# Four token ranges in place of three in a fused graph and expert layer: routing beside the expert stage, sums over heads as additions, reordered powers and gathers

## The chip, the cores and the metric

One core of one Trainium2 chip runs the whole kernel in one launch. The metric is the device time in microseconds, from start to end of one execution. All arithmetic is in float32.

## The reference

6250 tokens with 256 channels pass one layer. `x` is normalised; then

- a graph part: for each edge, the four heads' logits are a sum of one number of the target and one of the source, leaky ReLU and a softmax over the four heads follow, and the result of token n is the sum over the four heads of alpha(n, h) times the projected row of 64 channels, xt[col[n], h, :]. The same 64 numbers are added to each quarter of the row. Only the first 6250 edges are used;
- a mixing part: linear attention over all tokens (a softmax of the keys over the tokens, a context matrix of 8 heads), times a sigmoid gate from a small two-layer network, then a projection;
- both are added to `x`. The new rows are normalised again, a router (256 x 8) picks the two best of 8 experts for each token, each expert normalises, scales, multiplies by 256 x 1024, applies GELU and multiplies by 1024 x 256, and the two results are added with the weights of the router.

Only the chosen 2 of 8 experts are computed for a token: 12500 pairs of token and expert.

## The kernel before

Tokens lie in 49 tiles of 128. SBUF holds the new rows `xe`, the keys, and `xT`. The stages follow each other:

1. up to 96 us: statistics and projections of each tile; tables for the graph part go to HBM;
2. to 149 us: the keys and their maximum over all tokens (VectorE, L932). GpSimd meanwhile gathers the rows of the graph part from HBM, two indirect DMAs a tile (L466, L469), five tiles a batch, into a ring of two batches;
3. to 195 us: exponents and the context matrix;
4. the **unit stage**, to 339 us. `UNITS` are 14 groups of 4 or 3 tiles in turn. TensorE runs gate(u), mixed(u) and proj(u-1) (L1410); VectorE gated(u), then the new rows of unit u-1 (L1002), their variance (L1008 to L1011), and in between the graph batches: head_logits, head_mix (L894: a product with alpha over all heads, L906, then a reduce over the heads, L908) and add_rows (L922). ScalarE sums the squares (L695) and writes normalised rows (L704). GpSimd raises the variances to the power -0.5 (L421), which scaled2(u) on VectorE waits for. SP stores the new rows (L315) and the normalised rows `x4p` (L342);
5. the **expert stage**, to the end: 105 tiles of 128 pairs, sorted by expert.

**Routing.** The tokens are cut into three ranges of 11, 14 and 24 tiles (`RANGES`). For each, VectorE picks the experts (choose, L1024), TensorE counts positions (counted, L1395), VectorE computes the slots (place, L1064) and the list of tiles of this range (tiles, L1096), and GpSimd scatters two records per tile of tokens to `slots` in HBM (L484), each an indirect DMA. When all of a range are in, the whole table is fetched back (load_slots, L487). Tiles 0 to 13 of the expert stage hold pairs of range 0 only, tiles 14 to 41 of ranges 0 and 1, the rest all. `PLACED = {7: 0, 10: 1}` says that ranges 0 and 1 are placed at units 7 and 10; range 2 is chosen, counted and placed in the first tiles of the expert stage.

**An expert tile t.** GpSimd reads the list and gathers 128 rows of `x4p` (gather, L508, issue at L514). SP stores them to `regroup` (L290) and loads them back in another order (L299), fetches the expert's w1, 1 MB, into one of two buffers (L281), and does this in one fixed order, step_w: fetch of tile s+2, load of s+3, store of s+4. VectorE transposes in blocks (turn, L1173), ScalarE scales (rows, L734), TensorE runs hidden(t), 64 matmuls recorded as 32 rows with their loads (L1428), ScalarE applies GELU (L743), TensorE runs second(t-1) (L1439), VectorE adds the bias (L1157) and weights the result (L1161), and GpSimd copies the row numbers (where, L520) and adds to the output by an indirect DMA (add, L529), each after the one before has landed (L527).

**The hand-over** sets the order around the change. GpSimd's queue, between unit 7 and the expert stage:

```
AHEAD = [(7, 0), (8, 4), (9, 9), (10, 14), (11, 20), (11, 22)]
for units, upto in AHEAD:
    inverse_spreads2(units)      # powers of all units below
    scatter(done, upto)
...
inverse_spreads2(12)
load_slots(0)
```

Then come gather(0), the power of unit 12, gather(1), the power of unit 13 and four scatters. On SP the stores and loads of tiles 0 and 1 stand in the last step of the unit loop (u = NU + 1, L335), after the normalised rows of unit 12. TensorE starts hidden(0) once all new rows are there (L1443) and ScalarE's rows(0) is done.

Of the kernel before, what the change touches and what calls it, by code (L numbers as in the profile page):

```python
# [31 lines left out]
RANGES = [(0, 11), (11, 25), (25, NT)]  # L32
LISTS = [14, 28, FT - 42]
LAT = [0, 14, 42, FT]
COLS = NE * NT + 1
assert all(128 * k <= 2 * P * b - NE * (P - 1) + P - 1 for k, (_, b) in zip(LAT[1:3], RANGES))


def gps_layer(nc, x, edges, wk, wqT, wv, wgnn, attn, wproj, bproj, vecs, wg1, bg1, wg2,
# [7 lines left out]
    with ExitStack() as ctx:  # L47
# [84 lines left out]
        w1_tile = (GM[:, :, :].rearrange("p t c -> p (t c)")[:, 0:2048], X[:, 5400:5400 + NK * HID])  # L132
# [19 lines left out]
        ge, gd = (xtake(JM * NE)[0:1, :] for _ in range(2))  # L152
# [4 lines left out]
        tab = [X[:, TABAT + 2 * COLS * j:TABAT + 2 * COLS * (j + 1)] for j in range(3)]  # L157
        tab_i = [a.bitcast(i32) for a in tab]
        W1B = 5400
# [7 lines left out]
        def sems(prefix, names):  # L167
# [18 lines left out]
        g_al, g_lk, g_mx, g_sub, g_exp, g_sum, g_inv, g_alpha, g_prod, g_mix, g_addx, g_addl = sems(  # L186
            "g", "al lk mx sub exp sum inv alpha prod mix addx addl")
# [6 lines left out]
        l_tab, l_br = sems("l", "tab0 tab1 tab2"), sems("l", "br")[0]  # L194
# [42 lines left out]
        PLACED = {7: 0, 10: 1}  # L237
# [4 lines left out]
        def pairs(engine, a, b, step):  # L242
            with engine.Fori(a // 2, b // 2) as i:
                step(2 * i, 0, i)
                step(2 * i + 1, 1, i)

        @block.sync
        def _(sp):
# [53 lines left out]
            for u in range(NU + 2):  # L302
                if u < NU:
# [47 lines left out]
            step_w(0, 0, 0)  # L351
            step_w(1, 1, 0)
            pairs(sp, 2, LAT[1] - 2, step_w)
            sp.wait_ge(s_list, 2)
            pairs(sp, LAT[1] - 2, LAT[2] - 2, step_w)
            sp.wait_ge(s_list, 3)
            pairs(sp, LAT[2] - 2, FT - 5, step_w)
# [12 lines left out]
        def _(pool):  # L370
# [1153 lines left out]
```

## Time and profile before

| | |
|---|---|
| median of 3 runs | 1117.17 us (1116.6 to 1117.95) |
| the profiled execution | 1117.7 us |
| its span, first to last instruction | 1115.9 us |
| mean granted TensorE clock | 0.973 |
| busy in the span: PE, PEld, ACT, DVE, POOL | 1049.8, 912.0, 486.8, 368.8, 593.1 us |
| DMA moved | 213.16 MB |

PE is TensorE's matmuls, PEld its weight loads, DVE is VectorE, ACT ScalarE, POOL GpSimd, SP the engine that issues most DMAs. A row of a timeline has the start in us, the duration in us, the engine, the line and the operation, what it writes and reads, how many instructions are merged in it, and in brackets the engine's idle time ahead of it with what ended it. "SPq" rows are issues of DMAs, not their transfers.

### The profile page before, as it was taken

How to read it: one execution, taken by the hardware profiler on the slowest of the kernel's cores; microseconds unless marked ns; L12 is line 12 of the kernel's file. 1: busy time of each engine (PE TensorE's matmuls, PEld its weight loads, DVE VectorE, ACT ScalarE, POOL GpSimd, SP SyncE). 2: the span in 40 equal slices, each digit the busy share in tenths (PEclk: the TensorE clock that was granted, in tenths of full speed). 3: DMA queues.
4: the chain of work that ended last, by engine and by line, in shares of the span. 5: the costliest groups of instructions: out<-in, count | busy, mean ns of one | idle time of the engine just before them, and what ended most of it. 6: DMA issues, size and time to landing. Idle time of an engine off the chain costs nothing.

```text
span 1115.9 us, 25078 instructions
## 1 busy us (share of the span) xinstructions
PE 1049.8 (94%) x6224; PEld 912.0 (82%) x6225; DVE 368.8 (33%) x1043; ACT 486.8 (44%) x1416; POOL 593.1 (53%) x687
## 2 busy tenths in 40 slices
PE   7999979997792999999999999999999999999996
PEld 5667858554452998999999999999999999999995
DVE  4562686668952431111111111111111111111111
ACT  2656631243453544444444444444444444444441
POOL 2655777684555676777765444444443444444432
PEclk9999989998986999999999999999999999999999
DMA  9333122464357777777788877777777777777772
GB/s 284 102 92 101 54 55 56 133 214 143 124 170 266 209 194 229 226 230 230 223 230 236 234 225 224 224 224 224 223 224 225 223 224 224 223 223 222 224 208 43
DMA packets 150631, 213.16 MB, mean 191 GB/s; under 512 B 77120, under 2 KB 130368, under 8 KB 136000
## 3 DMA queue, kind: packets, MB, share of 16 engines
q1 hardware_dynamic: 121888, 176.26, 49.9%
q0 software_dynamic: 27456, 36.39, 15.0%
q10 hardware_dynamic: 1248, 0.08, 0.1%
q8 instruction: 14, 0.23, 0.1%
q14 instruction: 25, 0.20, 0.1%
HBM read 164.01 MB, written 48.66 MB: 191 GB/s over the span
## 4 chain that ended last, share of the span: by engine, by line
PE 64%; POOL 10%; DMA 9%; issue 7%; DVE 5%; POOLq 1%; ACT 1%; DVEq 0%; SPq 0%; ACTq 0%
PE bank L1428 23%; PE bank L1439 22%; PE bank L1219 11%; DMA rows_out<-RING,GM 5%; PE bank L1340 4%; POOL slots L484 4%; POOL RING L514 2%; PE bank L1351 1%; POOL rows_out L529 1%; POOL RING L466 1%; POOL RING L469 1%; PE bank L1214 1%; POOLq L506 1%; DMA X<-slots 1%; DMA regroup<-RING 1%
## 5 line engine op out<-in xcount | busy, mean ns | idle before, releaser
L743 ACT ACTIVATE HGT<-bank,GM 128x128 f32<-128x128 f32 x840 | 228.0, 383 | 364.6 <-PE bank L1428 364.6
L1439 PE MATMUL bank<-KX,HGT 128*128 x1680 | 379.9, 379 | 0.2 <-ACT HGT L743 0.2
L1439 PEld LDWEIGHTS bank<-KX,HGT 128*128 128x128 f32 x1680 | 311.6, 190 | 38.1 <-issue 0.4
L529 POOL DMA_INDIRECT rows_out<-RING,GM x105 | 167.9, 1599 | 263.7 <-DMA rows_out<-RING,GM 233.8
L1428 PE MATMUL bank<-RING,GM 128*128 128x128 f32 x1696 | 200.5, 277 | 22.4 <-ACT RING L734 20.0
L1428 PEld LDWEIGHTS bank<-RING,GM 128*128 128x128 f32 x1696 | 198.9, 194 | 27.2 <-issue 24.9
L1428 PEld LDWEIGHTS bank<-RING,X 128*128 128x128 f32 x1664 | 193.8, 192 | 3.7 <-issue 1.2
L1428 PE MATMUL bank<-RING,X 128*128 128x128 f32 x1664 | 194.3, 275 | 0.8 <-issue 0.8
L1157 DVE TENSOR_TENSOR RING<-bank,X 128x256 f32<-128x256 f32 x105 | 44.6, 425 | 373.7 <-issue 244.0
L514 POOL DMA_INDIRECT RING<-x4p,GM x105 | 104.8, 999 | 88.4 <-POOL GM L511 75.4
L734 ACT ACTIVATE RING<-RING,GM 128x128 f32<-128x128 f32 x210 | 108.1, 637 | 50.7 <-DVE RING L1173 50.6
L484 POOL DMA_INDIRECT slots<-KX x98 | 97.6, 996 | 28.9 <-issue 25.0
L1173 DVE STREAM_TRANSPOSE RING<-RING 128x256 f32<-128x256 f32 x105 | 46.6, 444 | 134.5 <-DMA RING<-regroup 133.5
L520 POOL COPY GM<-X 128x1 int32 x105 | 81.8, 779 | 0.0
L1161 DVE TENSOR_SCALAR RING<-RING,X 128x256 f32<-128x256 f32 x105 | 37.9, 361 | 102.3 <-DVE RING L1157 95.2
L1219 PE MATMUL bank<-wa,KX 128*128 128x373 f32 x196 | 68.7, 490 | 0.0
L466 POOL DMA_INDIRECT RING<-xt_table,edges_i x49 | 55.6, 1135 | 23.9 <-issue 13.9
L469 POOL DMA_INDIRECT RING<-al_table,edges_i x49 | 52.6, 1074 | 14.9 <-issue 14.9
L1219 PE MATMUL bank<-KX 128*128 128x512 f32 (+2 forms) x116 | 53.3, 608 | 6.5 <-DVE X L1069 3.4
L695 ACT ACTIVATE KX<-X 128x256 f32<-128x256 f32 x49 | 24.4, 499 | 72.7 <-DVE X L1002 72.7
L1219 PEld LDWEIGHTS bank<-KX 128*128 128x128 f32 x116 | 23.8, 219 | 34.5 <-issue 20.7
L1219 PEld LDWEIGHTS bank<-wa,KX 128*128 128x128 f32 x196 | 36.2, 197 | 18.1 <-issue 1.7
(230 smaller groups left out, 898.4 us busy)
## 6 DMA issues: line engine op xcount, KB each, us to landing
GM<-w_in SPq DMA_DIRECT2D x53, 1024.0 KB
X<-w_in SPq DMA_DIRECT2D x52, 1024.0 KB
regroup<-RING SPq DMA_DIRECT2D x105, 128.0 KB
RING<-regroup SPq DMA_DIRECT2D x105, 128.0 KB
KX<-w_in SPq DMA_DIRECT2D x8, 1024.0 KB, 5.8
xt_table<-KX SPq DMA_DIRECT2D x7, 1036.0 KB, 4.5
X<-x_in SPq DMA_DIRECT2D x6, 896.0 KB, 11.0
rows_out<-X SPq DMA_DIRECT2D x7, 512.0 KB, 3.0
```

What stands on the lines that cost most here:

```text
L466: nc.gpsimd.indirect_dma_start(out=ring[:, s, 0:ROW], out_offset=None, in_=xt_table, in_offset=bass.IndirectOffsetOnAxis(ap=edges_i[:, 2 * ...
L469: nc.gpsimd.indirect_dma_start(out=ring[:, s, ROW:TAB], out_offset=None, in_=al_table, in_offset=bass.IndirectOffsetOnAxis(ap=edges_i[:, 2 ...
L484: nc.gpsimd.indirect_dma_start(out=slots[:, :], out_offset=bass.IndirectOffsetOnAxis(ap=slot_i[:, t, k:k + 1], axis=0), in_=pay[:, t, k, : ...
L514: nc.gpsimd.indirect_dma_start(out=xs[:, u, :], out_offset=None, in_=x4p[0:(RANGES[r][1] * P if r < 2 else NP + P), :], in_offset=bass.Ind ...
L520: nc.gpsimd.tensor_copy(idx[:, 2 + u:3 + u], tab_i[r][:, ds(tile_of(t), 1)]).then_inc(f_si, 1)
L529: nc.gpsimd.indirect_dma_start(out=out, out_offset=bass.IndirectOffsetOnAxis(ap=idx[:, 2 + u:3 + u], axis=0), in_=yw[:, u, :], in_offset=N ...
L734: last = nc.scalar.activation(dst, src, ACT.Identity, scale=flng_sb[:, ds(e + k * NE, 1)], bias=flnb_sb[:, ds(e + k * NE, 1)])
L743: last = nc.scalar.activation(hidT[:, u, c * P:(c + 1) * P], bank[4 + 2 * u + c // HC][:, ds(c % HC * P, P)], ACT.Gelu, bias=b1_sb[:, ds(e ...
L1173: nc.vector.transpose(xq[:, u, :], xr[:, u, :]).then_inc(f_x, 1)
L1219: mm = nc.tensor.matmul(out, lhs(k), rhs(k), start=(k == 0), stop=(k == NK - 1))
L1428: mm = nc.tensor.matmul(bank[4 + 2 * u + c // HC][:, c % HC * P:(c % HC + 1) * P], w1_tile[u][:, k * HID + c * P:k * HID + (c + 1) * P], x ...
L1439: mm = nc.tensor.matmul(bank[1 + u][:, 0:C], hidT[:, u, c * P:(c + 1) * P], w2_all[:, ds(e * (2 * HC * C) + c * C, C)], start=(c == 0), st ...
```

## The change

- `RANGES` become four: 7, 11, 14 and 17 tiles; the lists hold 6, 22, 28 and 49 expert tiles. The fourth table moves w1's second buffer and b2 in `X` from column 5400 to 6200, so SP's loads of b2 and w1 wait for the rows of units up to tile 39 instead of 35. The second scratch row of tiles() goes.
- Choosing, placing and listing are timed apart: range 0 is chosen at the end of unit 5, counted and placed at 6, listed at 9; range 1 at 10, 11 and 12. Ranges 2 and 3 are routed beside the expert stage: choose before result(1) and result(8), counted before hidden(3) and hidden(10), place before result(3) and result(10), tiles before result(4) and result(11), odds on ScalarE before its steps 3 and 10.
- The reduce over heads becomes two additions.
- GpSimd: at most five scatters stand between two powers in the unit stage; gathers 0 and 1 stand ahead of the power of unit 10, the powers of units 11 and 12 ahead of three and four scatters each, the power of unit 13 behind gather(3). The scatters of range 1 (22) are finished within the first six gathers, eight of them after gather(5), and its table is fetched before tile 6 is gathered. Then each step is add(t-6), gather(t), and from t = 9 two scatters.
- The copy of the row numbers moves from GpSimd (where) to VectorE (in result).
- SP stores and loads tiles 0 and 1 at u = NU, ahead of the last new rows; VectorE's turn(0) and ScalarE's rows(0) move into the unit loop, too.
- Steps 0 to 13 of the expert stage are written out; the hardware loops begin at 14.

```diff
-RANGES = [(0, 11), (11, 25), (25, NT)]
-LISTS = [14, 28, FT - 42]
-LAT = [0, 14, 42, FT]
+RANGES = [(0, 7), (7, 18), (18, 32), (32, NT)]
+LAT = [0, 6, 28, 56, FT]
...
-        PLACED = {7: 0, 10: 1}
+        CHOSEN, PLACED, LISTED = {5: 0, 10: 1}, {6: 0, 11: 1}, {9: 0, 12: 1}
...
+        def steps(engine, a, b, step, at):
+            marks = sorted({a, b, *(t for t in at if a < t < b)})
+            for lo, hi in zip(marks, marks[1:]):
+                if lo in at:
+                    at[lo]()
+                if lo < 14:
+                    for t in range(lo, hi):
+                        step(t, t % 2, t // 2)
+                else:
+                    pairs(engine, lo, hi, step)
...
             for u in range(NU + 2):
+                if u == NU:
+                    for t in range(2):
+                        store(t, t, 0)
+                        load(t, t, 0)
...
                 if u == 13:
                     for j in range(2):
-                        sp.wait_ge(b_outd[j], 16 * 5)
-                    sp.wait_ge(b_xf, 35)
+                        sp.wait_ge(b_outd[j], stored(39, j))
+                    sp.wait_ge(b_xf, 39)
...
-                if u == NU + 1:
-                    for t in range(2):
-                        store(t, t, 0)
-                        load(t, t, 0)
...
-            AHEAD = [(7, 0), (8, 4), (9, 9), (10, 14), (11, 20), (11, 22)]
-            done = 0
-            for units, upto in AHEAD:
+            for units, upto in ((6, 4), (7, 9), (8, 14)):
                 inverse_spreads2(units)
-                scatter(done, upto)
-                done = upto
+                scatter({4: 0, 9: 4, 14: 9}[upto], upto)
+            inverse_spreads2(9)
             for j in range(2):
-                pool.wait_ge(b_outd[j], stored(21, j))
-            pool.wait_ge(b_xf, 21)
-            inverse_spreads2(12)
+                pool.wait_ge(b_outd[j], stored(18, j))
+            pool.wait_ge(b_xf, 18)
             load_slots(0)
+            inverse_spreads2(10)
...
-            FILL = {0: (13, 0), 1: (14, 4), 3: (14, 6), 5: (14, 4)}
+            FILL = {1: ((11, 3), (12, 3), (13, 4)), 3: ((14, 4),), 5: ((14, 8),)}
             for t in range(6):
                 gather(t, t % 2, t // 2, 0)
...
-            where(0, 0, 0)
             for j in range(2):
                 pool.wait_ge(b_outd[j], 16 * (NU // 2))
-            for t in range(6, LAT[2] + 6):
+            pool.wait_ge(b_xf, NT)
+            load_slots(1)
+            for t in range(6, 46):
+                add(t - 6, t % 2)
                 enter(t)
                 gather(t, t % 2, t // 2, list_of(t))
-                add(t - 6, t % 2)
-                where(t - 5, 1 - t % 2, list_of(t - 5))
-                r = 1 if done < 2 * RANGES[1][1] else 2
-                more = min(2 * RANGES[r][1] - done, 3 if r == 1 else 2)
+                r = 2 if done < 2 * RANGES[2][1] else 3
+                more = min(2 * RANGES[r][1] - done, 2 if t >= 9 else 0)
...
-                nc.vector.tensor_reduce(GM[:, a:e, :], ring[:, s:s + n, 0:HG * HW].rearrange("p t (h c) -> p t c h", h=HG), AX.X, ALU.add).then_inc(g_mix, 1)
+                nc.vector.tensor_tensor(rows4[:, :, 0:2, :], rows4[:, :, 0:2, :], rows4[:, :, 2:4, :], ALU.add).then_inc(g_half, 1)
+                dve.wait_ge(g_half, b + 1)
+                nc.vector.tensor_tensor(GM[:, a:e, :], rows4[:, :, 0, :], rows4[:, :, 1, :], ALU.add).then_inc(g_mix, 1)
...
                 dve.wait_ge(f_y1, t + 1)
                 if not (isinstance(t, int) and t < 2):
                     dve.wait_ge(f_add, 16 * t - 16)
+                nc.vector.tensor_copy(idx[:, 2 + u:3 + u], tab_i[r][:, ds(w_of(t), 1)]).then_inc(f_si, 1)
...
-            turn(0, 0, 0)
-            turn(1, 1, 0)
-            choose(2)
-            turn(2, 0, 1)
-            turn(3, 1, 1)
...
+            for t in range(1, 4):
+                turn(t, t % 2, t // 2)
...
+            steps(dve, 0, FT - 5, both, {0: lambda: enter(0), 1: lambda: choose(2), 3: lambda: place(2), 4: lambda: tiles(2),
+                                         8: lambda: choose(3), 10: lambda: place(3), 11: lambda: tiles(3), 14: lambda: None,
+                                         **{LAT[r]: (lambda r=r: enter(r)) for r in range(1, END + 1)}})
...
             second(0, 0)
-            counted(2)
...
+            steps(pe, 2, FT - 1, step, {3: lambda: counted(2), 10: lambda: counted(3), 14: lambda: None,
+                                        **{LAT[r] - 2: (lambda r=r: pe.wait_ge(s_list, r + 1)) for r in range(1, END + 1)}})
```

## Rows read from the trace of the kernel before

**Rows 1.** The page, part 2: TensorE's busy tenths in 40 slices of 27.9 us.

```profile
PE   7999979997792999999999999999999999999996
```

**Rows 2.** The windows: stretch, length, busy us of each engine, clock, DMA share, GB/s.

```profile
340.00:354.00 14.00, 0.00 (x0) 0.00 (x0) 2.38 (x12) 5.13 (x13) 7.26 (x8) 0.59 0.99 364
...
602.00:1102.00 500.00, 499.18 (x3410) 470.01 (x3410) 85.44 (x212) 216.09 (x708) 204.06 (x278) 1.00 0.77 220
```

**Rows 3.** TensorE's timeline in the unit stage and at the first expert matmul.

```profile
238.65 2.85 PE L1219 MATMUL bank<-KX 128*128 128x384 f32 x8
...
257.36 4.37 PE L1219 MATMUL bank<-KX 128*128 128x384 f32 x8 [2.57 <-DVE KX L993]
...
304.51 0.77 PE L1401 MATMUL bank<-X,KX 128*128 128x112 f32 x2 [6.75 <-DVE KX L993]
...
358.99 5.66 PE L1428 MATMUL bank<-RING,GM 128*128 128x128 f32 x32 [19.95 <-ACT RING L734]
```

**Rows 4.** TensorE's timeline in the expert stage: hidden(2), hidden(34) and hidden(104).

```profile
373.29 3.82 PE L1428 MATMUL bank<-RING,GM 128*128 128x128 f32 x32
...
602.91 3.83 PE L1428 MATMUL bank<-RING,GM 128*128 128x128 f32 x32 [0.82 <-DMA GM<-w_in]
...
1094.88 3.73 PE L1428 MATMUL bank<-RING,GM 128*128 128x128 f32 x32
```

**Rows 5.** The timelines of VectorE and GpSimd while batch 6 is mixed.

```profile
215.91 1.68 DVE L906 TENSOR_TENSOR RING<-RING,lg 128x1460 f32<-128x1460 f32 x1
...
216.05 2.36 POOL L466 DMA_INDIRECT RING<-xt_table,edges_i  x1 [0.30 <-issue]
...
217.63 2.64 DVE L908 TENSOR_REDUCE GM<-RING 128x365 f32<-128x1460 f32 x1
...
218.72 0.94 POOL L469 DMA_INDIRECT RING<-al_table,edges_i  x1 [0.30 <-issue]
```

**Rows 6.** VectorE's timeline, choose(1): its first and its last of 15 rows.

```profile
299.28 0.27 DVE L1045 TENSOR_TENSOR KX<-KX 128x112 f32<-128x112 f32 x1
...
303.48 0.39 DVE L1061 TENSOR_TENSOR_SCAN X<-HGS,X 128x112 f32<-128x112 f32 x1
```

**Rows 7.** SP's timeline at the hand-over: unit 12's rows, tile 0's store and load.

```profile
337.19 0.38 SPq L315 DMA_DIRECT2D rows_out<-X  x1
...
352.17 0.51 SPq L290 DMA_DIRECT2D regroup<-RING  x1
355.06 0.33 SPq L299 DMA_DIRECT2D RING<-regroup  x1
```

**Rows 8.** The timeline, tile 4 from gather to turn; tile 5's store and load.

```profile
369.63 1.00 POOL L514 DMA_INDIRECT RING<-x4p,GM  x1 [0.81 <-POOL GM L511]
...
375.64 0.67 SPq L290 DMA_DIRECT2D regroup<-RING  x1
...
379.81 0.45 DVE L1173 STREAM_TRANSPOSE RING<-RING 128x256 f32<-128x256 f32 x1 [5.01 <-DMA RING<-regroup]
...
380.42 0.32 SPq L299 DMA_DIRECT2D RING<-regroup  x1
```

**Rows 9.** The timeline around the fetch of the second table, with hidden(11).

```profile
417.13 0.97 POOL L484 DMA_INDIRECT slots<-KX  x1 [0.30 <-issue]
...
426.86 1.02 POOL L484 DMA_INDIRECT slots<-KX  x1 [3.59 <-DMA X<-slots]
...
430.16 1.01 POOL L514 DMA_INDIRECT RING<-x4p,GM  x1 [0.82 <-POOL GM L511]
...
439.45 3.81 PE L1428 MATMUL bank<-RING,X 128*128 128x128 f32 x32 [0.80 <-issue]
```

**Rows 10.** VectorE's timeline in the undisturbed stage: turn(36).

```profile
607.59 0.45 DVE L1173 STREAM_TRANSPOSE RING<-RING 128x256 f32<-128x256 f32 x1 [1.21 <-DMA RING<-regroup]
```

**Rows 11.** VectorE's timeline, the weighting of the last tile.

```profile
1107.48 0.35 DVE L1161 TENSOR_SCALAR RING<-RING,X 128x256 f32<-128x256 f32 x1 [0.76 <-DVE RING L1157]
```

More of the change, by code:

```diff
@@ L151, in gps_layer @@
         JM = max(LISTS)
-        ge, gd = (xtake(JM * NE)[0:1, :] for _ in range(2))
+        ge = HGS[:, :, :].rearrange("p u c -> p (u c)")[0:1, NE * NT:NE * NT + JM * NE]
         ev, cv = (xtake(JM)[0:1, :] for _ in range(2))
@@ L706, in norms, with rows, expert @@
                                          scale=rs2[:, t, 1:2], bias=nb[:, t:t + 1]).then_inc(b_xf, 1)
+            def rows(t, u, e):
+                act.wait_ge(f_x, t + 1)
+                if not (isinstance(t, int) and t < 2):
+                    act.wait_ge(f_h, t - 1)
+                for k in range(NK):
+                    src = xq[:, u, :].rearrange("p (i h b) -> p h i b", i=4, h=NK)[:, k]
+                    dst = xsT[:, u, k * P:(k + 1) * P].rearrange("p (b i) -> p i b", i=4)
+                    last = nc.scalar.activation(dst, src, ACT.Identity, scale=flng_sb[:, ds(e + k * NE, 1)],
+                                                bias=flnb_sb[:, ds(e + k * NE, 1)])
+                last.then_inc(f_xe, 1)
+            def expert(t):
+                return act.value_load(te[0:1, ds(t, 1)], min_val=0, max_val=NE - 1)
             def odds(r):
@@ L725, in _ @@
                     odds(PLACED[u])
-            def rows(t, u, e):
-                act.wait_ge(f_x, t + 1)
-                if not (isinstance(t, int) and t < 2):
-                    act.wait_ge(f_h, t - 1)
-                for k in range(NK):
-                    src = xq[:, u, :].rearrange("p (i h b) -> p h i b", i=4, h=NK)[:, k]
-                    dst = xsT[:, u, k * P:(k + 1) * P].rearrange("p (b i) -> p i b", i=4)
-                    last = nc.scalar.activation(dst, src, ACT.Identity, scale=flng_sb[:, ds(e + k * NE, 1)],
-                                                bias=flnb_sb[:, ds(e + k * NE, 1)])
-                last.then_inc(f_xe, 1)
+                if u == NU:
+                    act.wait_ge(l_f, 3 * 16)
+                    act.wait_ge(s_list, 1)
+                    rows(0, 0, expert(0))
             def gelu(t, u, e):
@@ L745, in gelu @@
                 last.then_inc(f_ge, 1)
-            def expert(t):
-                return act.value_load(te[0:1, ds(t, 1)], min_val=0, max_val=NE - 1)
             def step_f(t, u, last=False):
@@ L1021, in scaled2, with turn @@
                                                op0=ALU.mult, op1=ALU.mult).then_inc(b_nb, 1)
+            def turn(t, u, h):
+                dve.wait_ge(f_ld[u], 16 * h + 16)
+                if not (isinstance(t, int) and t < 2):
+                    dve.wait_ge(f_xe, t - 1)
+                nc.vector.transpose(xq[:, u, :], xr[:, u, :]).then_inc(f_x, 1)
             def choose(r):
@@ L1146, in _ @@
                     place(PLACED[u])
-                    tiles(PLACED[u])
-                if u + 1 in PLACED:
-                    choose(PLACED[u + 1])
+                if u in LISTED:
+                    tiles(LISTED[u])
+                if u in CHOSEN:
+                    choose(CHOSEN[u])
+                if u == NU:
+                    turn(0, 0, 0)
             dve.wait_ge(l_b2, 16)
```

119 lines of the change are left out of this document (40 added, 79 removed).

## The prediction

> **What bounds the kernel now.** I read the page first [rows 1]: of its 40 slices TensorE (PE) leaves only the thirteenth nearly empty. The windows [rows 2] show two regimes: from 602 on TensorE is busy for 499.2 of 500 us, so nothing beside it can gain there; from 340 to 354 it has 0.00 while the DMA engines are 0.99 busy. TensorE's own timeline gives the rest [rows 3]. In the unit stage (201 to 339) it has five waits, from 2.57 us for the first to 6.75 for the fourth, 15.7 in sum, and behind them it runs at the lower clock: a mixed() of three tiles takes 4.37 us behind the first, 2.85 where nothing stood before it. I count 8.6 us of such loss. Then 19.95 us stand before the first expert matmul at 358.99. In the expert stage a tile costs (1094.88 - 602.91)/70 = 7.03 us, and from 373.29 to 602.91, 32 tiles or 224.9 us, 4.7 us are lost [rows 4]. So some 24 + 20 + 4.7 us are there to win, all by when tiles are ready, and each new wait of TensorE costs its length.
>
> **The sums over heads.** The reduce takes 2.64 us, the product of 1460 elements before it 1.68 [rows 5], or 1.15 ns an element. Two additions, of 730 and 365 elements, are then 0.92 + 0.54 = 1.5 us: 1.15 less, ten times. One of the ten stands on the chain, in batch 1, ahead of the last key maxima: -1.1. Against it: a gather of GpSimd that starts while VectorE multiplies two tiles of SBUF takes 2.36 us, one under the reduce 0.94 [rows 5]. The additions read two, so batch 0's hold up the gathers of batch 1 by up to 1.46, and these are on the same chain: +1.4. I take +0.3, bounds -1.1 and +1.4. The Trainium skill ("GPSIMD Engine Reference", Specifications) says that the two engines contend where a VectorE instruction has two SBUF inputs. By that rule, with which the trace agrees, the additions give back what they save here; without it the term would be -1.1.
>
> **The unit stage.** Range 0 (7 tiles) is chosen at unit 5, placed at 6 and listed at 9; range 1 (11 tiles) at 10, 11 and 12. choose() takes 4.6 us for 14 tiles [rows 6], so about 5.2 for 7 tiles with the six set-up operations of range 0, and 4.2 for 11. Now it starts for range 0 at 260.7, a unit later than in the change; there it follows the mix of batch 8, which ended at 256.6 and ends 2.3 sooner with two shorter mixes: 254.4 to 259.6. counted(0) waits for it and the first gated(6), 260.3, and TensorE is free from 253.2: a wait of 7.1, with 5 us of low clock behind it, as behind the 6.75. mixed(11) waits 2.7 behind the last additions and tiles(0), counted(1) 1.7 behind choose(1), mixed(12) 1.3 behind place(1). The sum is 12.8 + 5.0 = 17.8 against 24.3: -6.5, bounds -3 and -10. The powers stand behind fewer scatters, so the last wait goes. So unit 12's rows go out at 331.0 instead of 337.19 [rows 7], the 0.3 above included.
>
> **To the first expert matmul.** That takes 21.8 us now from the store of unit 12: gather(0) is ahead of this unit's power in GpSimd's queue, and SP's store for tile 0 (352.17) is behind the last rows; from its load (355.06) to the matmul it is 3.93 [rows 3, 7]. The change gathers tiles 0 and 1 near 309 and puts their stores and loads first at unit 14, so SP comes to the first one 5.8 us after unit 12's. But on SP's queue b2, two tiles of w1 (1.05 MB each) and 0.39 MB of rows are under way then: 3.54 MB at 364 GB/s [rows 2] are 9.7 us. 2.5 to the issue of b2, 9.7, 2.2 for the store itself and 3.93 make 18.3: -3.5, bounds -9.2 and 0. A store of 128 KB behind one fetch of w1 took 4.8 us until its load could go, one with a free queue 2.9 [rows 7, 8]. The Trainium skill ("DMA: Bandwidth & Descriptors", Queues, rings and completion order) says that a DMA engine consumes the descriptors of a ring in order. By that rule the store waits out the whole backlog, as summed; without it the sum would be 5.7 us less. The first expert matmul so comes at 349.3, 9.7 early.
>
> **Choosing range 2.** Before, choose(2) ran while VectorE waited for tiles, and hidden(3) began 21.4 us after hidden(0). Now it comes after turn(4), and counted(2) stands ahead of hidden(3). The chain: store 0 landed 345.4; gathers 2 and 3 at 347.4 and 349.4; the power of unit 13, now behind gather(3), done 351.8; three norms and their store 354.3; store(2) landed 356.9; gather(4) 358.0; turn(4) 10.2 later, as now (369.63 to 379.81 [rows 8]), 368.2; then 0.45, choose 4.55 and counted 1.3: hidden(3) at 374.5, 25.2 after hidden(0). That is +3.8, bounds +2 and +5.
>
> **The second list** begins with tile 6. gather(5) at 360.3, then eight scatters of 1.27 us, the last at 370.5; from a last scatter until the table is there 9.7 us [rows 9]; 2 more to gather(6): 382.2. In SP's queue the fetch of w1 for tile 5 stands behind the store of tile 6: from gather to matmul 9.3 us [rows 9]. So hidden(5) comes at 391.5 and was due at 388.6: +2.9, bounds 0 and +6. The 4.7 that TensorE loses now between 373 and 603 go with the old lists; about one wait like the 0.82 [rows 4] stays, as GpSimd still stops for two later tables: -3.9.
>
> **Choosing range 3.** counted(3) adds 1.3 us to TensorE's queue. In the undisturbed stage turn(t+4) comes 4.7 us after second(t) ends (602.91 to 607.59 [rows 4, 10]); with 0.45 for it and 5.1 for choose(3) of 17 tiles that is 10.2, and TensorE is there after 7.03: a wait of 3.2. From the late gather(6) on, place(2), tiles(2) and the results between them can push it to 5.9. I take the middle, 4.5, so +5.8, bounds +1.3 and +7.2. Three waits of some 3 to 4 us bring the low clock, but behind the first two the chain doesn't end on TensorE: +1.1, bounds 0 and +5.
>
> **Copies moved.** 105 copies of 0.78 us leave GpSimd for VectorE, which is idle 5 us of each tile: nothing in the middle. In the tail result() gets a second register load and a copy; the one there now takes 0.76 [rows 11]: +0.8, bounds 0.1 and 1. If VectorE's idle time weren't there, it would cost 0.9 a tile. Gathers now wait behind add(t-6), i.e. for result(t-6); they have some 4 us to spare in the undisturbed stage. ScalarE's two table loads for each odds() lie in its idle half.
>
> **Sum:** +0.3 - 6.5 - 3.5 + 3.8 + 2.9 - 3.9 + 5.8 + 1.1 + 0.8 = +0.8. The profiled execution took 1117.7 (span 1115.9 and 1.8 around it), 0.5 over the median of the runs shown: 1118.5 against it, 1118.0 as a median.
>
> **Rivals.** (1) The store of tile 0 is served beside the backlog, and the load goes out 8.7 after unit 12's store, not 14.4. All up to counted(3) hangs on it: 5.7 less, 1112.3. For it: one fetch in front cost only 1.9 more. Against: the engines are 0.99 busy. (2) SP isn't held by gather(6), as the table of range 1 lands sooner: the 2.9 and the 1.1 go, 1114.0. For it: GpSimd has some 6 us idle before store 0 lands. Against: the eight scatters stand behind gather(5) in its queue. (3) Slower: choose(3) is late by its whole chain. The wait is 5.9, and behind it TensorE loses 4.9 to the clock, as behind the 6.75 [rows 3], not 1.1: +1.4 + 3.8, 1123.2. It decides once the wait passes 5 us. For it: place(2), tiles(2) and two results are ahead of add(4), and that is ahead of gather(10). Against: if GpSimd has caught up by tile 11, the wait is 3.2.
>
> **Chances.** Forecast 0.34, (1) 0.18, (2) 0.16, (3) 0.32. A measurement of this kernel tells 0.2%, 2.2 us, from no change: faster 0.34, same 0.34, slower 0.32. As the signs are mixed, the range takes in all cases, 1109.5 to 1124.5; the likeliest one's own is 1115.5 to 1119.5.
>
> **What would show it.** The first expert matmul near 349; SP's load of tile 0 some 8 us behind its store (under 4 makes (1) right); in the expert stage a TensorE wait of 3 to 5 us ahead of the counts of range 2 and of range 3, and one near 389 that w1 releases; GpSimd's gathers stretched while the additions run. I am wrong if the matmul comes after 353 or before 345, or if no wait stands before counted(3).

## The result and the profile after

The changed kernel takes **1147.57 us** (median of 4 runs, 1142.91 to 1150.65) where the kernel before takes 1117.56 (4 runs beside it): a ratio of 1.026, 95% interval 1.024 to 1.028. The forecast was 1118.0, range 1109.5 to 1124.5. It is 30 us slower than forecast, far outside the range. The profiled execution took 1146.58 us, with a span of 1144.8. A run over 1.5% above the fastest of its kernel (one of e17, 1120.44 us) is in no median or ratio below.

The page after, part 2 and part 4: TensorE's busy tenths and granted clock in 40 slices of 28.6 us, and the chain that ended last.

```profile
PE   7999889979867898999999999999999999999996
...
PEclk9999989998877898999999999999999999999998
...
PE 51%; DMA 19%; POOL 9%; issue 9%; DVE 7%; DVEq 2%; SPq 1%; POOLq 1%; ACT 1%; ACTq 0%
```

The slices look much as in [rows 1]: a loss of half a us in a slice of 28.6 doesn't show there. The chain does show it: before, part 4 of the page had 64% TensorE and 9% DMA; now it is 51% and 19%. So look at windows with decimals, and at the timeline. The windows of after, the stretch of the expert stage (columns as in [rows 2]):

```profile
620.00:1120.00 500.00, 491.36 (x3327) 458.24 (x3326) 96.10 (x278) 218.04 (x691) 197.56 (x210) 1.00 0.74 220
```

TensorE is idle for 8.6 of 500 us; it was 0.8 in [rows 2]. The clock is 1.00 and the DMA share lower than before (0.74 against 0.77), so TensorE is not slower: it waits for something that comes late. TensorE's timeline of after, from the first expert matmul to hidden(3), then the count of range 3, hidden(34), hidden(40) and hidden(104) (columns: start, duration, engine, line, operation, number, and in brackets the idle time before and what ended it):

```profile
350.56 6.14 PE L1421 MATMUL bank<-RING,GM 128*128 128x128 f32 x32 [17.95 <-ACT RING L716]
...
364.87 3.81 PE L1421 MATMUL bank<-RING,GM 128*128 128x128 f32 x32 [0.70 <-issue]
368.51 3.62 PE L1432 MATMUL bank<-KX,HGT 128*128 x16
377.68 0.77 PE L1394 MATMUL bank<-X,KX 128*128 128x112 f32 x2 [5.55 <-DVE X L1064]
...
436.28 0.82 PE L1394 MATMUL bank<-X,KX 128*128 128x136 f32 x2 [5.62 <-DVE X L1064]
...
617.58 3.83 PE L1421 MATMUL bank<-RING,GM 128*128 128x128 f32 x32 [0.55 <-DMA GM<-w_in]
...
663.60 3.83 PE L1421 MATMUL bank<-RING,GM 128*128 128x128 f32 x32 [2.67 <-DMA GM<-w_in]
...
1123.12 3.73 PE L1421 MATMUL bank<-RING,GM 128*128 128x128 f32 x32
```

Set beside [rows 4], this is a ledger. hidden(2) comes at 364.87 instead of 373.29, 8.4 us early (forecast 9.7, for hidden(0)). From hidden(2) to hidden(34) it takes 252.7 us where it was 229.6: 23.1 more. From hidden(34) to hidden(104) it takes 505.5 where it was 492.0, which is 70 times 7.03: 13.5 more, in a stage that ran without any loss. -8.4 + 23.1 + 13.5 = 28.2. (With the one order of e1 below put right, 9.8 of the 23.1 stay, from the counts of ranges 2 and 3, and none of the 13.5.)

**One late tile, followed back.** hidden(40) at 663.60 waited 2.67 us for the expert's weights. These are the rows of GpSimd (gather L519, addition L531, table load L496) and SP (store L303, load L312, fetch of the weights L294) of the same profile ahead of it:

```profile
641.09 0.57 POOL L496 DMA_DIRECT2D X<-slots  x1 [4.92 <-DMA slots<-KX]
641.99 1.60 POOL L531 DMA_INDIRECT rows_out<-RING,GM  x1 [0.32 <-issue]
...
644.63 1.01 POOL L519 DMA_INDIRECT RING<-x4p,GM  x1 [0.84 <-POOL GM L516]
647.94 1.59 POOL L531 DMA_INDIRECT rows_out<-RING,GM  x1 [2.29 <-DMA rows_out<-RING,GM]
...
650.56 1.01 POOL L519 DMA_INDIRECT RING<-x4p,GM  x1 [0.83 <-DVE RING L1168]
...
655.10 0.37 SPq L303 DMA_DIRECT2D regroup<-RING  x1
656.92 0.36 SPq L294 DMA_DIRECT2D GM<-w_in  x1
```

It begins with the table of the last list (range 3): GpSimd stops 4.92 us until its scatters have landed, and the addition of tile 34 (641.99) is late by that. The addition of tile 35 (647.94) waits for the addition of tile 34 to land. Only then does the gather of tile 41 go (650.56). SP's store of tile 41 (655.10) waits for that gather, and the fetch of the weights of **tile 40** stands behind it in SP's queue (656.92), though its buffer has been free since hidden(38) ended near 650. This fetch takes 663.60 - 656.92 = 6.7 us to the matmul that waits for it. So an addition that lands late delays, beside the rows of the gather behind it, the weights of the tile ahead of that gather. Over tiles 50 to 99 (starts in the timelines, mean of 50) the gather goes out 20.8 us ahead of its hidden() instead of 27.3, and the fetch 7.1 instead of 9.5. What a fetch needs is not one number. The view of its line (L294, 440 to 960 us) has from issue to landing:

```profile
DMA to landing us min/median/max: 4.7/5.2/7.4
```

Before, the lead was 9.5 in every tile from 50 to 99 (9.45 to 9.49), over all of these. In after it swings between 4.8 and 9.5 around its mean of 7.1, so a slow landing or a late issue costs TensorE something, and nothing gives it back.

### The profile page after: what moved, and what is told of

Read it like the earlier page. It is cut to its first block, busy times and chain, and to the rows that moved or that the text cites. A ratio compares the mean times of both kernels' runs of the same rounds, so it can differ in the third digit from the quotient of the medians.

```text
span 1144.8 us, 24936 instructions
## 1 busy us (share of the span) xinstructions
PE 1061.4 (93%) x6234; PEld 916.1 (80%) x6235; DVE 382.3 (33%) x1209; ACT 497.7 (43%) x1419; POOL 578.8 (51%) x584
## 4 chain that ended last, share of the span: by engine, by line
PE 51%; DMA 19%; POOL 9%; issue 9%; DVE 7%; DVEq 2%; SPq 1%; POOLq 1%; ACT 1%; ACTq 0%
PE bank L1421 19%; PE bank L1432 18%; PE bank L1212 11%; DMA rows_out<-RING,GM 5%; DMA RING<-x4p,GM 4%; DMA RING<-regroup 3%; POOL RING L473 3%; POOL RING L476 3%; DMA regroup<-RING 2%; DMA GM<-w_in 2%; PE bank L1344 1%; POOL slots L491 1%; DVEq L1174 1%; PE bank L1207 1%; POOL GM L516 1%
## 5 line engine op out<-in xcount | busy, mean ns | idle before, releaser
L531 POOL DMA_INDIRECT rows_out<-RING,GM x105 | 167.7, 1597 | 300.3 <-DVE RING L1168 165.0
L1421 PE MATMUL bank<-RING,GM 128*128 128x128 f32 x1696 | 202.8, 279 | 26.3 <-ACT RING L716 17.9
L1421 PE MATMUL bank<-RING,X 128*128 128x128 f32 x1664 | 198.1, 278 | 7.9 <-issue 7.7
L519 POOL DMA_INDIRECT RING<-x4p,GM x105 | 106.1, 1011 | 90.4 <-POOL GM L516 77.9
L516 POOL COPY GM<-X 128x1 int32 x105 | 77.3, 737 | 11.9 <-DMA regroup<-RING 9.2
L1168 DVE TENSOR_SCALAR RING<-RING,X 128x256 f32<-128x256 f32 x105 | 38.1, 363 | 63.8 <-issue 63.8
L1167 DVE COPY GM<-X 128x1 int32 x105 | 16.2, 154 | 98.1 <-DVE RING L1163 70.2
```

Source lines behind the costliest of these rows:

```text
L516: nc.gpsimd.tensor_copy(idx[:, u:u + 1], tab_i[r][:, ds(tile_of(t), 1)]).then_inc(f_gi, 1)
L519: nc.gpsimd.indirect_dma_start(out=xs[:, u, :], out_offset=None, in_=x4p[0:(RANGES[r][1] * P if r < END else NP + P), :], in_offset=bass.I ...
L531: nc.gpsimd.indirect_dma_start(out=out, out_offset=bass.IndirectOffsetOnAxis(ap=idx[:, 2 + u:3 + u], axis=0), in_=yw[:, u, :], in_offset=N ...
L1421: mm = nc.tensor.matmul(bank[4 + 2 * u + c // HC][:, c % HC * P:(c % HC + 1) * P], w1_tile[u][:, k * HID + c * P:k * HID + (c + 1) * P], x ...
```

## The experiments

In all diffs a minus is the changed kernel's line unless another is named. The ratio is always to the kernel before, run beside on the same chip (medians 1118.32, 1118.93 and 1118.6 us in the three groups of experiments: e1 to e3 and e8; e11 to e14; e4, e6, e16 and e17). The kernel after was not run beside them: a difference to its 1147.57 carries the 0.8 to 1.4 us by which these medians differ from the 1117.56 beside it.

### The order of gather and addition, and the copy

e1_gather_first turns one order back, in the loops from tile 6 on:

```
-                add(t - 6, t % 2)
                 enter(t)
                 gather(t, t % 2, t // 2, list_of(t))
+                add(t - 6, t % 2)
...
-                    add(t - 6, u)
                     gather(t, u, i, r)
+                    add(t - 6, u)
```

> The kernel after with one order turned back: from tile 6 on, GpSimd issues the gather of tile t ahead of the addition of tile t-6, as in the kernel before; the copy of the row numbers stays on VectorE. Theory (the gather behind the addition takes the lead of the transfers): hidden(81) stands 28.2 us behind before in the kernel after, hidden(18) only 6.9, so 21 us were lost in between; they come back, and the time is 1147.6 - 21 = about 1126 (1122 to 1131); gathers start more than 25 us ahead of their tile's first matmul in the steady stage instead of 18 to 21, and the waits of TensorE from tile 18 to 81 are gone. Rival 1 (the copy of row numbers on VectorE makes result() and so the addition late): nothing changes, 1145 to 1150. Rival 2 (the four ranges and their two counts, 5.55 and 5.62 us of waiting, set a lag that the rest only carries on): 1145 to 1150 as well.

Measured: **1115.67 us** (1114.05 to 1121.25), ratio 0.9991 [0.9973, 1.0009]. 31.9 us are gone with one order (30 by the ratios), more than the 21 expected (5 of them are taken up under "What stays open"). The mean lead of the gathers over tiles 50 to 99 is 27.4 us.

e2_copy_on_gpsimd keeps the addition first and gives the copy back to GpSimd:

```
-                nc.vector.tensor_copy(idx[:, 2 + u:3 + u], tab_i[r][:, ds(w_of(t), 1)]).then_inc(f_si, 1)
...
                 add(t - 6, t % 2)
                 enter(t)
                 gather(t, t % 2, t // 2, list_of(t))
+                where(t - 5, 1 - t % 2, list_of(t - 5))
...
```

> The kernel after with the copy of the row numbers back on GpSimd (behind the gather) and the addition still ahead of the gather. Theory (order of gather and addition): GpSimd has a copy more per tile and the gather is as late as in the kernel after, so 1145 to 1151, the gathers' lead 18 to 21 us. Rival 1 (the copy on VectorE is the cause): the 21 us come back, 1124 to 1130. Rival 2 (the ranges): 1145 to 1150.

Measured: 1137.38 us (1129.94 to 1143.53), ratio 1.0183 [1.0117, 1.025]. Neither side's number: most of the loss stays, but the median is below what the theory gave. The four runs fall in two pairs, 1129.9 and 1131.3, and 1143.5 twice; the profile is of the faster pair. A mean gather lead of 20.6 us, as in the kernel after, goes with it.

e3_both_back has both edits turned back, so GpSimd's step is gather, addition, where, as before.

> The kernel after with GpSimd's step wholly as before: gather, addition, copy of the row numbers. Theory: as with the gather ahead alone, 1122 to 1131, and within 2 us of that run (result() is 0.75 us shorter at the end). If the two edits only hurt together or each hurts a part, this run is more than 4 us faster than the one with the gather ahead alone. Rival 2 (the ranges): 1145 to 1150.

Measured: **1112.02 us** (1110.24 to 1119.06), ratio 0.9953 [0.9933, 0.9974]. With the step of before, the rest of the change is 0.5% faster than before. That is 3.7 us less than with the copy on VectorE, at the edge of what these runs tell apart, and between the 2 and 4 us that the expectation had set as its marks. Both runs are below the 1122 to 1131 expected.

e8_before_add_first is the kernel before with that one order turned:

```
+                add(t - 6, t % 2)
                 enter(t)
                 gather(t, t % 2, t // 2, list_of(t))
-                add(t - 6, t % 2)
                 where(t - 5, 1 - t % 2, list_of(t - 5))
...
+                add(t - 6, u)
                 gather(t, u, i, 2)
-                add(t - 6, u)
```

> The kernel before with that one order turned: from tile 6 on the addition of tile t-6 ahead of the gather of tile t, nothing else changed. Theory: the lead of the gathers falls from 27.4 us to about 20, TensorE meets late weights and rows here and there, and the time is 1117.5 + 15 to 25 = 1132 to 1143. Rival 1 and rival 2 (copy on VectorE, ranges): 1116 to 1119, since neither is in this kernel.

Measured: **1133.78 us** (1127.64 to 1141.36), ratio 1.0119 [1.0059, 1.0178]. So the order alone, with no range, copy or addition of the change, costs 15.5 us, by the interval 6.6 to 19.9. Here too the runs fall in two pairs, 1127.6 and 1127.9, and 1139.7 and 1141.4, and the profile is of the slower one. The windows of e1 from 440 to 960 us (length, busy us of TensorE, its loads, VectorE, ScalarE and GpSimd, clock, DMA share, GB/s):

```profile
440.00:960.00 520.00, 520.00 (x3554) 489.40 (x3553) 106.65 (x331) 227.43 (x740) 257.28 (x274) 1.00 0.78 225
```

The same stretch of e2:

```profile
440.00:960.00 520.00, 510.52 (x3458) 474.33 (x3457) 97.50 (x251) 228.34 (x726) 266.71 (x338) 1.00 0.75 219
```

Of e8:

```profile
440.00:960.00 520.00, 503.08 (x3407) 467.49 (x3407) 87.96 (x213) 224.66 (x710) 261.33 (x333) 1.00 0.76 218
```

And of the kernel after:

```profile
440.00:960.00 520.00, 504.43 (x3397) 467.44 (x3396) 105.48 (x315) 224.21 (x708) 250.21 (x265) 1.00 0.73 213
```

TensorE's idle time is 520 less the second number: 0.0, 9.5, 16.9 and 15.6 us. It is there in all three kernels with the addition first, with either routing and with the copy on either engine, and in none of this comparison with the gather first (0.0 in e3 too, 1.0 before). The size goes with which pair was profiled: 9.5 in e2 in its faster, 16.9 in e8 in its slower. What GpSimd waited for ahead of its additions in the same stretch (us, times) tells the same. After:

```profile
  DMA rows_out<-RING,GM: 86.0, 29
  DVE RING L1168: 80.1, 25
```

And e1, where the wait for the result (L1168) is down to 12.9 us:

```profile
  DMA rows_out<-RING,GM: 80.1, 26
  DMA regroup<-RING: 72.1, 22
...
  DVE RING L1168: 12.9, 5
```

The 72.1 us that the view puts down to `regroup` are a wait for the addition before, too: add() waits for nothing else but its result, and that had been ready for 1.1 us or more each time. So GpSimd waits about as long in both, some 190 and 180 us in all, and in e1 up to 152 of them are for the addition before to land. In e1 the gather has gone out by then; in after it stands behind.

### By which way the late gather reaches TensorE

e14_fetch_from_scalar leaves the addition first and takes the fetch of the weights out of SP's queue:

```
             def step_w(s, u, h):
-                fetch_w1(s + 2, u)
...
             def gelu(t, u, e, fetch=True):
                 act.wait_ge(f_h, t + 1)
+                if fetch:
+                    e2 = act.value_load(te[0:1, ds(t + 2, 1)], min_val=0, max_val=NE - 1)
+                    act.dma_start(w1_tile[u], w1[:, ds(e2 * (NK * HID), NK * HID)]).then_inc(f_w1[u], 16)
...
```

> The kernel after, the addition still ahead of the gather; from tile 2 on the expert's first weights are fetched from ScalarE's queue, as soon as hidden(t-2) is done, instead of from SP's queue behind the store of tile t-1. It asks how the shorter lead of the gather reaches TensorE. Reading 1 (by SP's queue: a store that waits for a late gather holds the fetch of the weights behind it; the rows themselves come in time): TensorE's waits in the expert stage go, and most of the 21 us come back: 1126 to 1133. Reading 2 (the gathered rows are late themselves, or the DMA engines are short of time): 1142 to 1150, and the waits stand as they are. In both the gathers' lead stays near 20 us.

Measured: **1130.34 us** (1128.43 to 1139.01), ratio 1.0127 [1.0087, 1.0167]: reading 1. TensorE's idle time from 440 to 960 is 4.4 us instead of 15.6, and the list of its waits there (engine, line, releaser, us, times, longest) has changed its releaser. In after these are the weights, of the odd tiles ("issue"; in the seven longest of the eight the matmul starts 0.09 us behind the landing of its fetch) and of the even ones:

```profile
PE bank L1421 <- issue: 7.7, 8, 2.1
PE bank L1421 <- DMA GM<-w_in: 7.4, 8, 2.7
```

In e14 it is ScalarE's rows:

```profile
PE bank L1423 <- ACT RING L713: 3.9, 6, 1.2
```

In this stretch 11.2 of the 15.6 us went by the weights, and what is left is put down to the rows themselves. Over the whole stage the share is smaller: from hidden(2) to hidden(104) e14 takes 745.2 us, against 758.3 in after and 731.3 in e1, so half of the 27 us is back. Another 6.0 us of the gain stand ahead of hidden(0) (344.58), where the edit changes nothing (see "What stays open"). The mean lead of the gathers is 18.0 us.

### The ranges' counts and the hand-over

e6_counts_later is the kernel after, with the counts of ranges 2 and 3 and what follows them one tile later:

```
-{3: lambda: counted(2), 10: lambda: counted(3), ...
+{4: lambda: (pe.wait_ge(s_list, 2), counted(2)), 11: lambda: counted(3), ...
```

> The kernel after, its order of addition and gather kept, with the counts of ranges 2 and 3 one tile later on TensorE. It has waits of 5.55 and 5.62 us ahead of them, each with slow matmuls behind. If these waits were a loss of their own, beside that of the late gathers, 5 to 12 us go: 1136 to 1143. If the gathers behind the additions set the pace from tile 6 on, whatever the ranges do (the kernel before with this order alone lost 23.5 us in its profile), the idle time of TensorE between 440 and 960 us stays above 12 us (15.6 in the kernel after), and the time never comes near 1117.

Measured: 1135.5 us (1134.34 to 1139.02), ratio 1.016 [1.0143, 1.0178]. Both waits ahead of the counts are gone, 12 us with them (some 5 of these stand in the profile ahead of hidden(0), see "What stays open"), a wait of 3.96 us comes up at hidden(5), and 16.9 us of idle time from 440 to 960 stay. The ranges' counts are a loss of their own, and not the cause of the steady one.

e12_counts_later is the same edit on e3:

> The kernel with GpSimd's step wholly as before (1112.0 us), and the counts of ranges 2 and 3 on TensorE one tile later, ahead of hidden(4) and hidden(11) instead of hidden(3) and hidden(10); the placing, the odds and the lists move one tile too. In its profile TensorE waits 5.88 us ahead of the first count, takes 6.48 us for the next hidden() instead of 3.73, and waits 1.17 us ahead of the second. Theory: VectorE's choice is done by then and both waits go, with the slow matmuls behind them: 1112.0 - 5.9 - 2.7 - 1.2 = about 1102 (1101 to 1107). Rival (the wait only moves: the choice stands behind result() of VectorE, or the place, later now, makes the scatters and the list of range 2 late): 1109 to 1114.

Measured: 1107.9 us (1107.13 to 1110.78), ratio 0.9905 [0.9881, 0.9929]; 4.1 us less than e3, where 9.8 were expected, and in neither side's range. Its timeline of TensorE at the count of range 2 says why:

```profile
374.35 0.37 PE L1408 MATMUL bank<-X,KX 128*128 128x112 f32 x2
...
375.38 3.82 PE L1435 MATMUL bank<-RING,GM 128*128 128x128 f32 x32
379.03 3.62 PE L1446 MATMUL bank<-KX,HGT 128*128 x16
386.82 6.20 PE L1435 MATMUL bank<-RING,X 128*128 128x128 f32 x32 [4.17 <-issue]
```

No wait stands before the count, but hidden(5) waits 4.17 us, and takes 6.20 instead of 3.73. This is the wait for the second list that the prediction had put at hidden(5). In the kernel after it lay under the longer wait ahead of the count of range 2.

e13_early_stores, on e3, puts the stores and loads of tiles 0 and 1 ahead of SP's fetches of biases and weights:

```
-                if u == NU:
-                    for t in range(2):
-                        store(t, t, 0)
-                        load(t, t, 0)
...
+                if u == 12:
+                    store(0, 0, 0)
+                    store(1, 1, 0)
                 if u == 13:
+                    load(0, 0, 0)
+                    load(1, 1, 0)
```

> The kernel with GpSimd's step wholly as before (1112.0 us), and SP's stores of tiles 0 and 1 issued in unit 12, their loads in unit 13, ahead of the fetches of the expert's biases and first weights instead of behind them. In its profile hidden(0) starts after a wait of 17.90 us that ScalarE's rows(0) ended, and in the kernel after the first store took 10.0 us behind the fetches. Theory (the transfer of the rows is late only because it queues behind those fetches): hidden(0) starts 3 to 6 us sooner, and the time is 1106 to 1110. Rival (the first weights, 1 MB each, land no sooner, so that hidden(0) waits for them instead): 1111 to 1113, the wait then ended by a DMA.

Measured: 1108.65 us (1105.91 to 1111.45), ratio 0.9907 [0.9882, 0.9932]. The first expert matmul comes at 339.64, 4.6 us sooner than in e3 (344.24), and the time is in the theory's range; but the wait is now the weights', as the rival said:

```profile
339.64 5.23 PE L1436 MATMUL bank<-RING,GM 128*128 128x128 f32 x32 [10.57 <-DMA GM<-w_in]
```

e11_all has both edits:

> Both of the other two together, on the kernel with GpSimd's step wholly as before: counts one tile later and stores of tiles 0 and 1 ahead of the fetches. If both theories hold they add up, at most, to 1112.0 - 9.8 - 5 = 1097; 1097 to 1104. If hidden(0) only comes sooner to wait longer for the count behind it, the two overlap: 1103 to 1109. If neither does anything, 1110 to 1114.

Measured: **1104.66 us** (1100.77 to 1105.91), ratio 0.9871 [0.9847, 0.9895], with e17 the fastest version here, 1.3% under the kernel before. The upper reading (they overlap) has it.

e16_all_fetch_scalar adds the fetch from ScalarE's queue, as in e14:

> The kernel with all of the good parts (1104.7 us: gather first, copy on GpSimd, counts one tile later, first stores early), and the expert's first weights from tile 2 on fetched from ScalarE's queue. In its profile hidden(5) waits 4.52 us and starts slowly (5.44 us instead of 3.73), and SP's fetch for it is issued at 373.76, behind the store of tile 6 (372.48), which waits for gather(6). Theory: that is the same holding up by SP's queue as in the steady stage; the fetch goes out some 8 us sooner and the wait is gone: 1104.7 - 4.5 - 1.7 = 1098.5 (1097 to 1101). Rival (the rows of tile 5 or 6 are late as well, or the DMA issues on ScalarE delay its gelus): 1102 to 1107.

Measured: 1111.24 us (1106.87 to 1122.62), ratio 0.9944 [0.9919, 0.9969]: the theory **fails**, and the time is above the rival's 1102 to 1107, too. Its waits of TensorE from 340 on:

```profile
PE bank L1438 <- DMA GM<-w_in: 10.4, 1, 10.4
PE bank L1438 <- ACT RING L729: 6.2, 5, 1.9
```

hidden(5) no longer waits, but ScalarE's rows are late five times, 6.2 us in all where e11 has 0.3, and 3.6 us of waits ahead of the counts are back. Between the two profiles lie 10.1 us (between the medians 6.6), of which 3.7 stand ahead of hidden(0) (340.52 against 336.84), where the two kernels are equal. The weights (1 MB) are now issued ahead of rows (128 KB) that they used to follow. That their bytes held up the rows is a reading of this list, and wasn't tried by itself.

e17_first_weights_early also fetches tile 0's weights in unit 12:

```
                     store(1, 1, 0)
+                    sp.wait_ge(g_addl, NB)
+                    sp.wait_ge(s_list, 1)
+                    fetch_w1(0, 0)
```

> The same, and the first weights of tile 0 fetched in unit 12, behind the stores of tiles 0 and 1, instead of behind the biases in unit 13. In the kernel without it hidden(0) starts at 336.84 after a wait of 10.22 us that the landing of these weights ended, while rows(0) had been done at 333.2; hidden(1) starts at 343.71, behind ScalarE's rows(1). Theory: hidden(0) starts near 333.5; hidden(1) only if the shorter backlog lets the last norms' rows go out sooner, so 0 to 4 us less than the run without it. Rival (the fetch in front holds up the transfers of the unit stage): 0 to 3 us more.

Measured: 1104.32 us (three runs, 1101.61 to 1107.9), ratio 0.9862 [0.9844, 0.9879]. hidden(0) starts at 334.04 instead of 340.52, and the time is 6.9 us less than e16's, where up to 4 were expected. It does not differ from e11's. In its profile the gathers of tiles 50 to 99 go out 20.9 us ahead, though they stand ahead of the additions, and TensorE waits 3.3 us for ScalarE's rows between 440 and 960: a short lead of the gathers can have another cause than this order, and which it is here was not looked into.

### The additions alone

e4_before_two_additions is the kernel before with this edit only:

```
-                nc.vector.tensor_reduce(GM[:, a:e, :], ring[:, s:s + n, 0:HG * HW].rearrange("p t (h c) -> p t c h", h=HG), AX.X, ALU.add).then_inc(g_mix, 1)
+                nc.vector.tensor_tensor(rows4[:, :, 0:2, :], rows4[:, :, 0:2, :], rows4[:, :, 2:4, :], ALU.add).then_inc(g_half, 1)
+                dve.wait_ge(g_half, b + 1)
+                nc.vector.tensor_tensor(GM[:, a:e, :], rows4[:, :, 0, :], rows4[:, :, 1, :], ALU.add).then_inc(g_mix, 1)
```

> The kernel before with the sums over heads as two additions in place of one reduce, nothing else. The prediction had +0.3 us for it, between -1.1 (the shorter mix of batch 1 is on the chain) and +1.4 (the gathers of batch 1 are held up by the additions). Theory now: the context matmuls begin 1.4 us sooner in the kernel after than before (147.82 against 149.23), so -1 to -3, in which the shorter mixes of the unit stage share: 1115.5 to 1118 where before takes 1118.5. Rival: no change in the whole, since the chain of choices sets the unit stage: 1118 to 1119.

Measured: 1115.7 us (1113.81 to 1117.19), ratio 0.997 [0.9956, 0.9984]: 2.9 us faster. In its timelines of VectorE and GpSimd, batch 0:

```profile
124.81 1.68 DVE L906 TENSOR_TENSOR RING<-RING,lg 128x1460 f32<-128x1460 f32 x1
126.53 0.92 DVE L908 TENSOR_TENSOR RING<-RING 128x730 f32<-128x730 f32 x1
127.48 0.54 DVE L910 TENSOR_TENSOR GM<-RING 128x365 f32<-128x365 f32 x1
```

```profile
127.61 1.23 POOL L466 DMA_INDIRECT RING<-xt_table,edges_i  x1 [0.30 <-issue]
129.14 1.09 POOL L469 DMA_INDIRECT RING<-al_table,edges_i  x1 [0.30 <-issue]
130.54 0.94 POOL L466 DMA_INDIRECT RING<-xt_table,edges_i  x1 [0.30 <-issue]
```

The durations, 0.92 and 0.54, are those forecast to the digit. The gather that starts under the second addition takes 1.23, not the 2.36 of [rows 5]. The context matmuls begin at 146.90 (before 149.23), and the rows of unit 12 go out at 331.91 (before 337.19).

## Why the prediction was wrong

**The step that failed** is the last sentence but one of "Copies moved": "Gathers now wait behind add(t-6), i.e. for result(t-6); they have some 4 us to spare in the undisturbed stage." It was priced at nothing. In profiles it costs 27 us: from hidden(2) to hidden(104) it takes 758.3 us in after and 731.3 in e1. In medians it is 31.9 between after and e1, and 15.5 on the kernel before alone (e8). Three things were wrong in it.

- It looked at one waiting, that for result(t-6), and not at the second: an addition also waits until the one before has landed (29 of the waits above, 86 us; a landing takes 3.7 to 8.9 us). Turned, the gather inherits both.
- It looked for the effect at the gather's own rows. These had their few us to spare, and come late only a little (e14: 4.4 us of idle time from 440 to 960). What had less is the fetch of the weights, which stands behind the store of the tile after it in SP's queue. A lead of 9.5 us against landings of up to 7.4 is 2.1 to spare, and the mean lead fell by 2.4.
- It reasoned with means. A mean lead of 7.1 is still over the median landing of 5.2, but both vary from tile to tile (leads down to 4.8, landings up to 7.4), and what TensorE loses at one tile no other gives back. [Rows 9] had shown the chain gather, store, fetch, hidden at the second list, and the prediction used it there, but not for the tiles behind it.

**The other steps**, against the kernel after:

- The sums over heads: forecast +0.3, bounds -1.1 and +1.4. e4 measured 2.9 us less between medians, and by the ratio of 0.997 between -1.8 and -4.9 us, outside the bounds. The set-off of 1.46 did not come: the three gathers in batch 0 were 0.29, 0.15 and 0.00 us over 0.94. The Trainium skill ("GPSIMD Engine Reference", Specifications) has VectorE and GpSimd contend where a VectorE instruction has two SBUF inputs; the trace agrees in kind. In size the hold-up here is that of a short instruction, where the prediction had taken that of the long product.
- The unit stage: the rows of unit 12 go out at 330.77 ([rows 7] 337.19; forecast 331.0). The waits ahead of counted(0), mixed(11) and counted(1) are 6.42, 2.37 and 1.78, forecast 7.1, 2.7 and 1.7. That the sum fits is partly luck: the additions alone bring these rows to 331.91 (e4), and six kernels with the same program up to there (e1, e2, e3, e6, e12, e14) have them at 324.5 to 326.2, 5 to 6 us ahead of the forecast.
- The first expert matmul: 350.56, forecast 349.3; but 344.2 to 345.9 in those six, around the 345 that the prediction had named as a sign of being wrong. From unit 12's rows to the matmul it is 19.8 in after and 19.4 in e1, forecast 18.3, so this step holds, and the 5 us lie ahead of it. SP's store of tile 0 goes out at 336.71 and its load at 346.73, 10.0 us later, as the backlog (9.7) says, not the under 4 of the first rival. The Trainium skill ("DMA: Bandwidth & Descriptors", Queues, rings and completion order) says that descriptors of a ring are taken in order; the 10.0 us agree, and so does e13, in which the stores ahead of the fetches brought the matmul to 339.64.
- Choosing range 2: forecast 25.2 us from hidden(0) to hidden(3), measured 379.84 - 350.56 = 29.3. Mis-sized by 4.1: from gather(4) (360.04) to turn(4) (372.75) it is 12.7 us instead of 10.2, since its store goes out 5.2 us behind the gather and not 3.0; the rest is in small parts before and behind.
- The second list: +2.9 was forecast on top, and doesn't show: hidden(5) follows at 395.36 without a wait. Its weights were as late as forecast: their fetch goes out at 386.27, and in e6, where hidden(5) waits for them, 4.9 us pass from the fetch to the matmul, which makes 391.2 (an estimate; forecast 391.5). But hidden(3) came 5.3 us later than forecast, so hidden(5) was not due before. The longer wait hides the other, and e6 and e12 uncover it (3.96 and 4.17).
- Choosing range 3: the wait is 5.62, forecast 4.5 between 3.2 and 5.9. This is near the third rival's number, and its way, too: it had gather(10) behind add(4), and in e1, with the gathers ahead, the wait is 2.31. So one rival did use the order that the main forecast priced at nothing, but for this one tile. The low clock behind the waits is there: the granted clock is 0.65 from 377.7 to 385.0 and 0.68 from 436.3 to 443.2, and hidden(3) takes 5.21 us instead of 3.73.
- The tail: result() has grown by 0.75 us at the last tile, forecast 0.8.
- The 4.7 us of loss between 373 and 603: in e1 it takes 154.7 us from hidden(12) to hidden(34), 22 times 7.03, so what lay there is gone as said. In after it takes 163.9, 9.2 more.
- Taken together, these terms of the expert stage (+3.8, +2.9, -3.9, +5.8 and +1.1, or +9.7) come to +10.0 in e1, the gathers ahead: 253.9 us from hidden(0) to hidden(34) where before takes 243.9. The single terms missed in both directions, so the sum is luck in part.
- Copies moved: nothing was forecast but the tail's 0.8; with the copy on VectorE e1 takes 3.7 us more than e3.

**What stays open.** Before tile 6, where their programs are equal, the profiles of e1 and after differ: the first expert matmul stands at 344.87 and 350.56. The same 344 to 346 is seen in e2, e3, e6, e12 and e14. In after TensorE waits 1.78 us ahead of the count of range 1, in e1 not, and behind it the gate of unit 12 takes 3.78 us instead of 1.98. The rows of unit 12 are then 5.3 us apart (330.77 and 325.46), and the granted clock from 300 to 325 is 0.80 and 0.96. It need not be the kernel: e1's own ten runs fall into six of 1114.05 to 1115.68 us and four of 1118.66 to 1121.25, about as far apart, though only one of them was profiled. What tips this was not tried. So some 5 of the 31.9 us may not be the order's, and e8, with nothing else changed, is the cleaner price: 15.5, between 6.6 and 19.9. What parts the pairs of e2 and e8, some 13 us apart, is open too. Two of e2's runs (1143.5) lie among those of after (1142.91 to 1150.65), two are over 11 us under them; result() is 0.75 shorter there.

## What to carry to other kernels

When an issue that waits is put ahead of one that did not, follow the second one's consumers through every queue: what stands behind them there is late as well, and may be the thing with least to spare. Here a row addition delayed another tile's weights through two queues. Write down for each transfer its lead and its need, and compare the smallest lead with the longest need, not the means. And waits of neighbouring steps need not add: work out when each thing is ready and when it is due, and ask what is uncovered when the longest wait goes.

## What the runs showed of the hardware

- A fetch of 1 MB landed 5.2 us after its issue in the median, 4.7 at the least and 7.4 at the most, beside the expert stage's traffic of 213 GB/s (after, 440 to 960). Fetching it from ScalarE's queue, and so earlier, was no gain once SP's queue was on time: e16 is 6.6 us slower than e11, by a cause that was not isolated, and e17 equal to it.
- An accumulating indirect DMA of 128 rows landed 4.9 us after its issue in the median, 3.7 at the least and 8.9 at the most (after, 440 to 960). This spread is one that the leads have to cover.
- A gather's issue on GpSimd, 0.94 us beside the reduce ([rows 5]), took 1.23 us beside an addition of 0.54 us (e4), 1.42 beside a maximum of 0.69 (L932 of the kernel before, at 109.24) and 2.36 beside a product of 1.68 ([rows 5]): in these the hold-up grows with the length of VectorE's instruction.
